# A vision tower on one core: how weights reach the stages, how rows are scattered, and how the experts' first product is laid on the array

### What does this kernel compute?

```python
# after the first attention block; x is (64, 196, 192)
N, E, D, F = 64 * 196, 8, 192, 768
capacity = int(1.25 * N / E)
probs = softmax(xf @ switch_w + switch_b)
prob_max, routes = max(probs), argmax(probs)
rank = place of each token among those of its expert, by falling prob_max
keep = rank < capacity
dest_e = where(keep, routes, E)
...
h = gelu(xe @ w1 + b1)        # (E, capacity, 192) -> (E, capacity, 768)
y = h @ w2 + b2               # -> (E, capacity, 192)
...                           # each kept token gets its row of y, times prob_max
```

### Which lines change?

Weights of 97 or 98 rows are loaded as two transfers (a multiple of 16 rows, and the rest). Stage A's loads are divided over the queues of SyncE and ScalarE, and the first image's transfer comes ahead of them. All weights of stage D, and those of the first two experts, are loaded by ScalarE's queue during stage B, into tiles that stay. Stage B reads all rows ahead in eight transfers, searches 26 bits from a set floor instead of 30 from zero, and scatters from the slot table without copies of its columns, each scatter waiting for the one eight before it. In stage C the 192 features are cut as 128 and 64: two output blocks take their 128-row products, and then their 64-row products, which lie in the upper and lower half of the array's rows; the constants are GELU's bias.

```diff
+def load(eng, tile, dram, arrived):
+    whole = tile.shape[0] // 16 * 16
+    eng.dma_start(tile[0:whole], dram[0:whole]).then_inc(arrived, 16)
+    if whole < tile.shape[0]:
+        eng.dma_start(tile[whole:tile.shape[0]], dram[whole:tile.shape[0]]).then_inc(arrived, 16)
...
@@ stage_a, SyncE @@
-            load_all(sp, [(ident[:], dr["ident"]), (basis[:], dr["basis"]), (we[:], dr["we"]), (be[:], dr["be"]),
...
-                          (vpar[:], dr["vpar"])], weights_in)
+            load(sp, wq_t, dr["wq_t"], weights_in)
+            load(sp, wpos, dr["wpos"], weights_in)
...
+            load(sp, b2, dr["b2"], weights_in)
@@ stage_a, ScalarE @@
-            act.wait_ge(weights_in, 16 * 17)
-            act.wait_ge(consts_set, 9)
...
+            load_x(Half(0, -1))
+            load(act, we, dr["we"], weights_in)
...
+            load(act, ws, dr["ws"], weights_in)
+            act.wait_ge(weights_in, W_IN)
+            act.wait_ge(consts_set, 9)
@@ stage_b @@
-        xrow = [sb(f"b_xrow{n}", [T, 2, D]) for n in range(4)]
-        idx = [sb(f"b_idx{n}", [T, 2], INT32) for n in range(4)]
+        xrow = sb("b_xrow", [T, COLS, D])
...
-        BITS = 30
+        x_in = sem("b_x_in")
+        PARTS = 8
+        BITS = 26
+        FLOOR = 0x3C000000
@@ stage_b, SyncE @@
+            for n in range(PARTS):
+                at = slice(IMAGES // PARTS * n, IMAGES // PARTS * (n + 1))
+                sp.dma_start(xrow[:].rearrange("p (i c) f -> p i (c f)", c=2)[:, at], dr["xf"].rearrange("i p f -> p i f")[:, at]
+                             ).then_inc(x_in, 16)
...
-            with sp.Fori(0, IMAGES // 4) as i:
-                for n in range(4):
-                    sp.wait_ge(row_free[n], i + 1)
-                    sp.dma_start(xrow[n][:].rearrange("p c f -> p (c f)"),
-                                 dr["xf"][bass.ds(4 * i + n, 1)].rearrange("a p f -> (a p) f")).then_inc(x_in[n], 16)
@@ stage_b, GpSimd @@
-            with pool.Fori(0, IMAGES // 4) as i:
-                for n in range(4):
-                    pool.tensor_copy(idx[n][:], slot[:, bass.ds(8 * i + 2 * n, 2)]).then_inc(idx_done[n], 1)
-                for n in range(4):
-                    pool.wait_ge(x_in[n], 16 * i + 16)
-                    pool.wait_ge(idx_done[n], i + 1)
-                    pool.sem_inc(fence, 1)
-                    for c in range(2):
-                        pool.indirect_dma_start(out=dr["rows"], out_offset=bass.IndirectOffsetOnAxis(
-                            ap=idx[n][:, c:c + 1], axis=0), in_=xrow[n][:, c, :], in_offset=None
-                            ).then_inc(scattered[n], 16)
-                for n in range(4):
-                    pool.wait_ge(scattered[n], 32 * i + 32)
-                    pool.sem_inc(row_free[n], 1)
+            pool.wait_ge(x_in, 16 * PARTS)
...
+            for n in range(COLS):
+                if n >= 8:
+                    pool.wait_ge(scattered[n % 8], 16 * (n // 8))
+                pool.sem_inc(fence, 1)
+                pool.indirect_dma_start(out=dr["rows"], out_offset=bass.IndirectOffsetOnAxis(ap=slot[:, n:n + 1], axis=0),
+                                        in_=xrow[:, n, :], in_offset=None).then_inc(scattered[n % 8], 16)
@@ stage_b, ScalarE, after its one Exp @@
+            for name, tile in held.items():
+                load(act, tile, dr[name], held_in)
+            for e in range(2):
+                for tiles, name in zip(expert, ("we1", "we1b", "we1c", "we2", "be2")):
+                    act.dma_start(tiles[e][:], dr[name][e]).then_inc(w_in[e], 16)
@@ stage_b, VectorE @@
-            dve.memset(bound[:], 0)
+            dve.memset(bound[:], FLOOR)
@@ stage_c, ScalarE @@
-                        act.activation(gT[n % 2][:, m, :], ps[:, UP + at % UPS, :], ACT.Gelu).then_inc(gelued, 1)
+                        act.activation(gT[n % 2][:, m, :], ps[:, UP + at % UPS, :], ACT.Gelu,
+                                       bias=b1[e2][:, m:m + 1]).then_inc(gelued, 1)
@@ stage_c, TensorE @@
-                for k in range(2):
-                    for s in range(SUB):
-                        last = pe.transpose(ps[0:F, k, s * 128:(s + 1) * 128], xs[n % 2][:, s, k * F:(k + 1) * F], ident[:])
+                for s in range(SUB):
+                    pe.transpose(ps[:, 0, s * 128:(s + 1) * 128], xs[n % 2][:, s, 0:128], ident[:])
+                    last = pe.transpose(ps[0:64, 1, s * 128:(s + 1) * 128], xs[n % 2][:, s, 128:D], ident[:])
...
-                    for m in range(M):
+                    for m in range(0, M, 2):
                         at = n * M + m
-                        pe.wait_ge(gelued, i * NB * M + at + 1)
-                        for k in range(2):
-                            last = pe.matmul(ps[:, UP + at % UPS, :], w1[e2][:, k, m * 128:(m + 1) * 128],
-                                             xT[n % 2][:, k, :], start=(k == 0), stop=(k == 1))
-                        last.then_inc(up_done, 1)
+                        pe.wait_ge(gelued, i * NB * M + at + 2)
+                        for j in range(2):
+                            pe.matmul(ps[:, UP + (at + j) % UPS, :], w1[e2][:, (m + j) * 128:(m + j + 1) * 128],
+                                      xT[n % 2][:, 0, :], start=True, stop=False)
+                        for j in range(2):
+                            rows = slice(64 * j, 64 * j + 64)
+                            pe.matmul(ps[:, UP + (at + j) % UPS, :], w1b[e2][rows, m // 2 * 128:(m // 2 + 1) * 128],
+                                      xT[n % 2][rows, 1, :], start=False, stop=True).then_inc(up_done, 1)
@@ stage_c, VectorE @@
-                dve.tensor_copy(xT[n % 2][0:F, :, :], ps[0:F, 0:2, :]).then_inc(xT_done[n % 2], 1)
+                dve.tensor_copy(xT[n % 2][:, 0, :], ps[:, 0, :])
+                dve.tensor_copy(xT[n % 2][0:64, 1, :], ps[0:64, 1, :])
+                dve.tensor_copy(xT[n % 2][64:128, 1, :], ps[0:64, 1, :]).then_inc(xT_done[n % 2], 1)
@@ stage_d, SyncE @@
-            load_all(sp, [(tile[:], dr[name]) for tile, name in weights], weights_in)
```

More of the change, by code:

```diff
@@ L130, in allocators, with loads @@
     return sb, sb2, sem, sem2
+def load(eng, tile, dram, arrived):
[3 more added lines that the diff above has]
+        eng.dma_start(tile[whole:tile.shape[0]], dram[whole:tile.shape[0]]).then_inc(arrived, 16)
+def loads(tiles):
+    return sum(2 if tile.shape[0] % 16 else 1 for tile in tiles)
 def load_all(sp, pairs, arrived):
@@ L208, in stage_a @@
         ps = ctx.enter_context(nc.psum_tensor("a_ps", [128, 8, 512], FP32))
+        W_IN = 16 * loads([ident, basis, we, be, wq, wk, wv, wo, w1, w2, b2, ws, n1, n2, wq_t, wpos, vpar])
         weights_in = sem("a_weights_in")
@@ L302, in _ @@
         def _(sp):
-            load_all(sp, [(ident[:], dr["ident"]), (basis[:], dr["basis"]), (we[:], dr["we"]), (be[:], dr["be"]),
-                          (wq[:], dr["wq"]), (wk[:], dr["wk"]), (wv[:], dr["wv"]), (wo[:], dr["wo"]),
-                          (w1[:], dr["w1"]), (w2[:], dr["w2"]), (b2[:], dr["b2"]), (ws[:], dr["ws"]),
-                          (n1[:], dr["n1"]), (n2[:], dr["n2"]), (wq_t[:], dr["wq_t"]), (wpos[:], dr["wpos"]),
-                          (vpar[:], dr["vpar"])], weights_in)
+            load(sp, wq_t, dr["wq_t"], weights_in)
+            load(sp, wpos, dr["wpos"], weights_in)
+            load(sp, vpar, dr["vpar"], weights_in)
+            load(sp, ident, dr["ident"], weights_in)
+            load(sp, basis, dr["basis"], weights_in)
+            load(sp, wk, dr["wk"], weights_in)
+            load(sp, w1, dr["w1"], weights_in)
+            load(sp, w2, dr["w2"], weights_in)
+            load(sp, b2, dr["b2"], weights_in)
             sp.wait_ge(wqp_copied, 3)
@@ L393, in _ @@
             pool.wait_ge(consts_set, 9)
-            pool.wait_ge(weights_in, 16 * 17)
+            pool.wait_ge(weights_in, W_IN)
             def scales_e(h):
@@ L527, in half @@
                 h.run(copy_keys, 0)
-            for n in range(-1, 6):
+            load_x(Half(0, -1))
+            load(act, we, dr["we"], weights_in)
+            load(act, be, dr["be"], weights_in)
+            load(act, n1, dr["n1"], weights_in)
+            load(act, wq, dr["wq"], weights_in)
+            load(act, wv, dr["wv"], weights_in)
+            load(act, wo, dr["wo"], weights_in)
+            load(act, n2, dr["n2"], weights_in)
+            load(act, ws, dr["ws"], weights_in)
+            act.wait_ge(weights_in, W_IN)
+            act.wait_ge(consts_set, 9)
+            for n in range(6):
                 half(Half(0, n))
@@ L538, in _ @@
         def _(pe):
-            pe.wait_ge(weights_in, 16 * 17)
+            pe.wait_ge(weights_in, W_IN)
             pe.wait_ge(consts_set, 9)
@@ L875, in _ @@
             dve.wait_ge(consts_set, 9)
-            dve.wait_ge(weights_in, 16 * 17)
+            dve.wait_ge(weights_in, W_IN)
             def flat(tile):
@@ L1135, in _, with stage_b @@
                 half(Half(0, n))
```

(140 more changed lines are left out.)

16 lines of the change are left out of this document (6 added, 10 removed).

### What did one profiled run look like?

How to read it: one execution, slowest core, us unless ns; L and a number is a source line. 1 busy time by engine, 2 the same in 40 slices (tenths; PEclk the granted TensorE clock), 3 DMA queues, 4 the chain that set the end, 5 groups by cost and what they waited for, 6 DMA issues and landing times. The chain is left out here.

```text
span 6079.7 us, 115432 instructions
## 1 busy us (share of the span) xinstructions
PE 5326.6 (88%) x47102; PEld 4488.7 (74%) x47102; DVE 2975.1 (49%) x9892; ACT 1950.6 (32%) x3270; POOL 842.0 (14%) x999
## 2 busy tenths in 40 slices
PE   4999999999999921069994699999999999999998
PEld 3888888888888820046662588888888888888887
DVE  1454444544454454001110366666666666666665
ACT  1443344343434300011110133333333333333333
POOL 0111111111111102500000111111111111111110
PEclk9999999999999955589997699999999999999998
DMA  3334343344344301211110000000000000000000
GB/s 105 114 110 121 115 120 113 115 120 120 110 118 116 116 8 34 89 62 54 55 56 32 15 13 11 10 12 11 11 11 11 11 10 12 11 10 12 11 11 5
DMA packets 266653, 334.40 MB, mean 55 GB/s; under 512 B 45587, under 2 KB 240812, under 8 KB 266570
## 3 DMA queue, kind: packets, MB, share of 16 engines
q1 hardware_dynamic: 242506, 262.81, 15.0%
q10 hardware_dynamic: 9216, 38.54, 2.0%
q0 software_dynamic: 14848, 31.88, 1.6%
HBM read 176.54 MB, written 156.60 MB: 55 GB/s over the span
## 5 line engine op out<-in xcount | busy, mean ns | idle before, releaser
L1440 PE MATMUL c_ps<-c_xT,c_w 97*128 97x512 f32 x768 | 338.1, 597 | 6.1 <-DVE c_xT L1463 6.1
L1809 POOL TENSOR_TENSOR d_rr<-d_vv,d_half_neg 98x2 f32<-98x2 f32 x64 | 44.5, 696 | 1747.0 <-DVE d_vv L2751 1747.0
L1413 ACT ACTIVATE c_gT<-c_ps 128x512 f32<-128x512 f32 x192 | 114.6, 597 | 528.5 <-PE c_ps L1440 528.5
L1440 PEld LDWEIGHTS c_ps<-c_xT,c_w 97*128 97x128 f32 x768 | 145.8, 191 | 177.5 <-issue 177.5
L581 PE MATMUL a_ps<-a_we,a_xin 128*98 128x192 f32 x1536 | 265.7, 330 | 2.4 <-issue 2.4
L1426 PE MATMUL c_ps<-c_ident,c_xs 128*96 128x128 f32 x256 | 34.1, 277 | 266.5 <-DMA c_xs<-rows 266.5
L1450 PE MATMUL c_ps<-c_w,c_gT 128*128 128x192 f32 x1536 | 258.0, 328 | 3.1 <-ACT c_gT L1413 3.1
L1450 PEld LDWEIGHTS c_ps<-c_w,c_gT 128*128 128x128 f32 x1536 | 248.7, 190 | 10.1 <-issue 6.3
L581 PEld LDWEIGHTS a_ps<-a_we,a_xin 128*98 128x98 f32 x1536 | 246.5, 166 | 3.4 <-issue 3.0
L1426 PEld LDWEIGHTS c_ps<-c_ident,c_xs 128*96 128x96 f32 x256 | 29.6, 128 | 282.8 <-DMA c_xs<-rows 267.5
L492 ACT ACTIVATE a_bT<-a_ps,a_n 96x196 f32<-96x196 f32 x128 | 46.8, 414 | 487.7 <-PE a_ps L557 487.7
(11 more groups left out here) (396 smaller groups left out, 13621.6 us busy)
## 6 DMA issues: line engine op xcount, KB each, us to landing
band_rows<-a_band SPq DMA_DIRECT2D x128, 603.3 KB
a_pos<-band_rows SPq DMA_DIRECT2D x128, 600.2 KB
a_xin<-in_x ACTq DMA_DIRECT2D x64, 588.0 KB, 3.7
rows<-a_zero SPq DMA_DIRECT2D x32, 678.0 KB
c_xs<-rows SPq DMA_DIRECT2D x32, 384.0 KB
rows<-c_yo POOLq DMA_DIRECT2D x32, 384.0 KB, 2.9
h_rows<-a_h SPq DMA_DIRECT2D x64, 147.0 KB
xf_rows<-a_xf SPq DMA_DIRECT2D x64, 147.0 KB
```

Of the source, the lines that this page charges most:

```text
L1413: act.activation(gT[n % 2][:, m, :], ps[:, UP + at % UPS, :], ACT.Gelu).then_inc(gelued, 1)
L1440: last = pe.matmul(ps[:, UP + at % UPS, :], w1[e2][:, k, m * 128:(m + 1) * 128], xT[n % 2][:, k, :], start=(k == 0), stop=(k == 1))
L1809: pool.tensor_tensor(rr[im][:], vv[im][:], half_neg[:, 0:2], ALU.pow).then_inc(hm_scaled, 1)
```

### How long did it take before?

| what | value |
|---|---|
| time, median of 3 runs | 6079.31 us (6074.57 to 6082.56) |
| the profiled execution: time, span | 6081.32 us, 6079.7 us |
| TensorE, matmul busy | 5326.6 us, 88% of the span |
| VectorE, ScalarE, GpSimd busy | 2975.1, 1950.6, 842.0 us |
| first transfer of stage A issued | 0.88 us (`a_ident`, 128 rows, issue 0.41 us) |
| first transfers of stages B and D issued | 2179.37 and 3263.65 us |
| first product of stage D | 3373.37 us |
| one scatter (`rows<-b_xrow,b_idx`) on GpSimd | 955 ns |
| one GELU of 128x512 in stage C | 597 ns |

### What was predicted before the run?

TensorE was taken to set the pace inside four stages and stand still at the seams, where most of the change acts. Savings of 49 + 18 + 68 + 15 + 55 + 95 = 300 us gave 5779 us, range 5715 to 5850.

### What happened to the run time?

Faster: a run takes 4.3% less time than it did.

The kernel after the change takes 5814.85 us (median of 4 runs, 5809.35 to 5816.45), against 6077.33 us before (also the median of 4 runs, 6074.57 to 6082.56); the ratio is 0.9566, 95% interval 0.9551 to 0.9581. The profiled execution's span is 5814.5 us.

The account below looks back on a forecast made before the run.

Parts of the forecast that it names:

- The start: Before the first product, at 65.99 us: 97-row loads split over two queues land by about 17, minus 49 us.
- Four search steps: Routing: one search step takes 4.46 us, so four fewer give minus 18 us.
- The entry of the last stage: Before the last stage's first product: with weights resident only slots and gathered rows remain, about 14 us; minus 95 us.
- The entry of the experts: Before the experts: their first weights come early, sparing one 97-row load, minus 15 us.
- The scatter: Routing, paced by GpSimd: without copies and the wait for the youngest scatter, 218 us becomes 150, minus 68.
- The experts: Experts' products: a pair of output blocks goes from four product times to about three; after deductions, minus 55 us.
- The overlap itself: Experts' 64-row products overlap, as in the first stage; 96 pairs would give 84 us.
- 0.2 us a pair: Experts: amount taken off the overlap's 84 us for each pair of output blocks.
- 0.3 a batch: Experts: us taken off the saving for each batch, since two GELUs now end together.
- The way to end slower: Scatter: one-by-one waits make each of 128 pay 5.4 us idle, 845 us instead of 150; time near 6470; slower: 0.02.

### Why the prediction came out as it did

The main cause of the gain: the seams, the stretches at the start and between the stages in which TensorE stands still. Of the 265 us between the two profiled spans (6079.7 and 5814.5), 93.5 went at the entry of the last stage, 57.8 in the scatter, 46.3 at the start, and 26.5 at the entry of the experts. At the start and at the two entries a load of 97 rows moved at about 25 GB/s before, with a busy share of the 16 transfer engines of 0.06 to 0.07, which is about one engine. With the last stage's weights split into 96 rows and one, but loaded at its own start on one queue, they moved at 270 GB/s, all engines busy, and the kernel took 5827.3 us, 12.5 above the changed kernel; loaded early but whole, 5815.4, the same as the changed kernel's 5814.9. So either remedy takes nearly all of that wait away. At the start, the split, the second queue and the order of the loads were not taken apart. At the entry of the experts the new cut is not needed: with the old tiles, split and loaded early, the first flip (rows turned to features on TensorE) still came 6.55 us after the scatter.

The forecast was 5779 us, within 5715 to 5850; the time is 5814.85. Point by point:

- The start was forecast at 49 us less and gave 46.3: the loads were to land by about 17 us, a figure given without working, and landed by 19.7.
- Four search steps at 4.46 us were forecast to give 18, and gave 17.7.
- The entry of the last stage was forecast to give 95, and gave 93.5: 24.1 us were left between the experts' last addition and its first product.
- The entry of the experts was forecast to give 15, the price of one 97-row load, and gave 26.5: TensorE stood idle for 33.0 us before and 6.55 after. That a 97-row load held it up was right, the size was misread. The forecast took the 14.85 us of one load's issue for the price of a 97-row load. But that load has 145.5 KB, 6 us at 25 GB/s by estimate; its issue stood behind two loads of 388 KB, each about 15 us at that rate. The load at the experts' entry has 582 KB, by the same estimate some 23 us, and the first flip waited for the rows issued behind it until 21 us after their issue.
- The scatter was forecast to fall from 218 to 150 us, and fell from 220.0 to 162.3. The step that missed is the gap: 1.2 us was allowed for a round of eight, but every scatter is followed by 0.30 us, 2.4 a round, so one comes each 1.26 us (0.96 of it busy). Against this, the 8.2 us of busy time in the sum still held the copies; eight scatters alone are 7.7. What the change took away was the copies and the wait at the end of each round, 13.67 us for eight before against 10.1 after; this is read from the timelines, and no run took the scatter's changes apart.
- The experts were forecast to give 55 us: a pair of output blocks goes from four product times to three, 84 us over 96 pairs, less a price for each pair and each batch. They gave 24.0; with their old cut put back alone, 25.2 us came back (5840.1 us). This is the step that missed most. The overlap itself came as forecast: with both 64-row products put on the same rows they took 1.91 us instead of 1.06, 0.2 of it the price of a change between row sizes. But two terms were too small, and one cost was left out. First, "I take off 0.2 us a pair" is the price of one change between 128-row and 64-row products; a pair has two, and takes 2.98 us where whole overlap would give 2.57. With two changes fewer in a batch, on top of finer waits for GELU, 11.4 us went (5774.9 against 5786.2). Second, "0.3 a batch, since two GELUs now end together" was 0.56 from the flips to the second products. Third, not foreseen: every eight batches, where no flips cover the GELUs and three copies instead of one stand before the first product, TensorE waited longer, and at two of three such places its clock fell. By the starts of the products, the new cut gave 48 us; the wait after the flips took 18 of them back, and these round ends the remaining 6. One wait for each GELU instead of one for all gave 28.6 us back (5786.2 us), more than the whole cut had gained.
- The way to end slower, every scatter paying for its own landing, did not come: no scatter after the first began more than the 0.30 us gap behind the one before it.

In sum the forecast of 300 us was 35 too high: experts 31 and scatter 10 too much, entry of the experts 11 too little, the rest 5. That the total came so near is in part luck: the experts' term was more than twice what they gave, and the misread entry made up for some of it.

The Trainium skill ("TensorEngine Tiling (Array Packing)", section "Key Properties") states that changing the tiling mode drains TensorE. The price that the runs show agrees with that: 0.2 us at each change between 128 and 64 rows, and none between products of the same rows.

### What carries over to other kernels?

Look at the rate of a slow load before moving it: here loads of 97 rows moved at a tenth of the rate of the same loads split into 96 rows and one, and for the last stage the split was worth nearly as much as hiding the load behind other work (all but 12 of 93.5 us). When products are packed side by side, count the changes between row sizes (0.2 us each here) and keep products of one size together. And when work that used to end one by one ends together, make the consumer wait piece by piece: replacing the single wait for all six GELUs gave 28.6 us, as much as the packing had gained.

### What did the runs show of the hardware that was not expected?

- A change between 128-row and 64-row products cost 0.2 us, in either direction. The next weights' load starts only with its product there (2639.53 us for both at one change), while between products of one size it overlaps them.
- An idle time of 0.40 us in the records cost 0.65 us of period: with one wait for each GELU the batch fell from 18.20 to 17.55 us. The recorded ends of products are modelled, and the start-to-start distances are the safer reading.
- An issue time is not the time of its own transfer: the load of 145.5 KB whose issue took 14.85 us needs about 6 us at 25 GB/s by estimate, and stood behind larger ones.
- After the two waits at the end of a round of eight batches (1.4 us for GELU, then, after the second products and the flips, 2.3 for the features) the granted clock fell to 0.50 for 2 us and more at two of three places, so to 1.2 instead of 2.4 GHz, and the first two 128-row products took 3.51 and 3.28 instead of 1.91 us; at the other place, after the same two waits, it stayed at 1.00. With the wait for GELU gone and 2.3 to 2.4 us for the features left, it stayed at 1.00 at all three. With the old cut put back it fell at one of three places after waits of 0.76 and 1.52 us. So which wait brings the fall is not shown; these are readings of one profiled execution of each kernel.
